# A two-layer graph kernel whose first pass is set apart, with x loaded into the sums

## The edit

The first pass of layer 1 is a copy of the loop's body of its own, begun without the pass count; the loop covers the passes after it. x is loaded straight into `acc` (no zeroing, no `x_part`, no addition), two steps ahead of the windows. A check in floating point looks whether a window begins on a place that isn't loaded by then; if so, the first pass adds into a spare place and one more pass is made. The setup is spread behind the first four steps. The first four gathers read `src_i` directly, and the copies to `idx` run a step ahead. Layer 2's weights are made after the middle stage.

```diff
+        def layer_passes(eng, kind, layer, passing):
+            L = layers[layer]
+            if layer == 0:
+                passing(0)
+            with eng.Fori(1 - layer, load_passes(eng, kind, layer)) as k:
+                eng.wait_ge(L.start, k + layer)
+                passing(k)
...
             def x_load(L, s):
+                first = s.n * (T * D)
                 if not s.fixed or s.n < NF // T:
-                    sp.dma_start(x_part[:, s.u],
+                    sp.dma_start(acc[:, bass.ds(first, T * D)].rearrange("p (t d) -> p t d", d=D),
                                  x[bass.ds(s.n * (T * P), T * P), :].rearrange("(t p) d -> p t d", p=P)).then_inc(L.x_in[s.u], 16)
...
-                    if s.live:
-                        if s.had(RING):
+                    i = s.back(-1)
+                    if i.live and i.had(RING):
...
+                        sp.dma_start(idx[:, i.u], index[:, bass.ds(i.n * T, T)]).then_inc(L.idx_in[i.u], 16)
...
-            nc.gpsimd.memset(acc[:, 0:HALF_ACC], 0.0).then_inc(acc_zero, 1)
+            nc.gpsimd.memset(acc[:, NF * D:DUMP + WC], 0.0).then_inc(tail_zero, 1)
...
+                    direct = s.fixed and s.n < RING
+                    if not direct:
+                        pool.wait_ge(L.idx_in[s.u], s.copies(16))
...
+                        at = index[:, s.n * T + t:s.n * T + t + 1] if direct else idx[:, s.u, t:t + 1]
...
-            pool.wait_ge(ready, 1)
-            gathers(layers[0], 0, x)
+            pool.wait_ge(src_in, 16)
+            gathers(layers[0], 0, x, src_i)
...
-            act.activation(rest_acc, zero[:, 0:1].broadcast_to([P, rest_acc.shape[1]]), ACT.Copy).then_inc(acc_zero, 1)
-            act.wait_ge(ready, 1)
...
+            def make_places():
+                dve.wait_ge(span_in, 32)
...
+            def find_early():
+                done(dve.tensor_scalar(wide[:], iota_i[:, 0:ET], P * WIN - T, None, ALU.bitwise_and))
+                done(dve.tensor_copy(ahead[:], wide[:]))
+                done(dve.tensor_tensor(ahead[:], low_f[:], ahead[:], ALU.subtract))
+                for e0, e1, w in edge_tiles_by_window:
+                    done(dve.tensor_scalar(ahead[:, e0:e1], ahead[:, e0:e1], float(w - T * (1 + X_AHEAD)), None, ALU.add))
+                done(dve.tensor_reduce(early_f[:], ahead[:, 0:LOADED * T], AX.X, ALU.max))
+                done(dve.tensor_scalar(early[:], early_f[:], 0.5, None, ALU.is_ge))
...
+            def make_sources():
...
+            def count_passes():
...
+                done(dve.tensor_tensor(passes0[0:1], passes[0:1], early[0:1], ALU.add))
...
+                dve.nop().then_inc(ready, 1)
+            between = (make_places, find_early, make_sources, count_passes)
...
-                def add_x(s):
...
-                    dve.scalar_tensor_tensor(to, x_part[:, s.u].rearrange("p t d -> p (t d)"), first_pass[:, 0:1],
-                                             to, ALU.mult, ALU.add).then_inc(L.x_added, 1)
+                def wait_for_x(s):
+                    last = s.fixed and s.n >= LOADED
+                    x_of = Step((QUADS - 1) // RING, (QUADS - 1) % RING, QUADS) if last else s.back(-X_AHEAD)
+                    dve.wait_ge(L.x_in[x_of.u], x_of.uses(16))
...
+                    if first_pass and s.fixed and s.n < len(between):
+                        between[s.n]()
...
+            for c in range(NB):
+                to = w1 if c == 0 else wt
...
+                dve.tensor_tensor(to[:], v1[:, c].unsqueeze(1).broadcast_to([P, 2 * B, D]),
+                                  comp[:, :, c:c + 1].broadcast_to([P, 2 * B, D]), ALU.mult).then_inc(w1_made, 1)
...
             edge_sums(layers[1], 1)
```

More of the change, by code:

```diff
@@ L73, in uses, with copies @@
         return (self.turn + self.past * per_pass + (1 - ago)) * each
+    def copies(self, each):
+        per_pass = (self.total - self.u - 1) // RING
+        return (self.turn + self.past * per_pass) * each
 def window(s):
@@ L128, in two_layer_rgcn @@
     LAST = (NT - 1) * D
+    DUMP = (NT + WIN - 1) * D
     assert R == A * B and A == 4 and ET % T == 0 and D * 2 == P
@@ L167, in two_layer_rgcn @@
         span = sb("span", [P, 2, ET], I32)
-        wide = sb("wide", [P, ET], I32)
         widest = sb("widest", [P, 1], I32)
         passes = sb("passes", [P, 1], I32)
+        passes0 = sb("passes0", [P, 1], I32)
+        early = sb("early", [P, 1], I32)
+        early_f = sb("early_f", [P, 1])
+        up = sb("up", [P, 2])
+        next_off = sb("next_off", [1, ET])
         off0 = sb("off0", [1, QUADS, T], I32)
@@ L219, in two_layer_rgcn @@
         shown = sb("shown", [P, RING, NG * D])
+        low_f = dense[:, 0, 0:ET]
+        wide = dense[:, 1, 0:ET].bitcast(I32)
+        ahead = dense[:, 2, 0:ET]
+        off_f = dense[0:1, 3, 0:ET]
         square_of_x1 = rows[:].rearrange("p (i r) t d -> p i (r t d)", i=2)
@@ L225, in two_layer_rgcn @@
         last_x1 = [shown[:, r] for r in range(RING)]
-        last_x1 += [x_part[:, 2 * r:2 * r + 2].rearrange("p i t d -> p (i t d)") for r in range(2)]
+        last_x1 += [spare[:, r] for r in range(2)]
         last_x1 += [w0[:].rearrange("k p b o -> k (p b o)")]
@@ L237, in two_layer_rgcn @@
         src_in = sem("src_in")
-        acc_zero = sem("acc_zero")
-        zero_made = sem("zero_made")
+        tail_zero = sem("tail_zero")
         made = sem("made")
+        types_in = sem("types_in")
+        drow_in = sem("drow_in")
+        mask_made = sem("mask_made")
+        lohi_made = sem("lohi_made")
+        ident_made = sem("ident_made")
+        is_b_made = sem("is_b_made")
+        src_h_made = sem("src_h_made")
+        w1_made = sem("w1_made")
         c_dve = sem("c_dve")
@@ L329, in two_layer_rgcn @@
         LAST_STORES = len(last_x1) + 1
-        X_LAG = 4
-        HALF_ACC = NT // 2 * D
+        X_AHEAD = 2
+        LOADED = QUADS - 1 - X_AHEAD
         def dense_tiles(s):
@@ L344, in load_passes @@
         def load_passes(eng, kind, layer):
-            count = passes1 if layer else passes
-            return nc.values_load(count[0:1, 0:1], engines=[kind], min_val=1, max_val=-(-NT // WINDOWS[0][1]) + layer,
+            eng.wait_ge(ready, 1)
+            count = passes1 if layer else passes0
+            return nc.values_load(count[0:1, 0:1], engines=[kind], min_val=1, max_val=-(-NT // WINDOWS[0][1]) + 1,
                                   skip_runtime_bounds_check_because="a span of node tiles over WIN")
@@ L418, in edge_loads, with step @@
             def edge_loads(L, layer, index):
-                passes_r = load_passes(sp, mybir.EngineType.SP, layer)
-                def step(s):
-                    if s.live:
-                        if s.had(RING):
[L424 to L427, removed]
+                def step(s, x_too):
+                    i = s.back(-1)
+                    if i.live and i.had(RING):
+                        for h in range(2):
+                            sp.wait_ge(L.rows_in[i.u][h], i.uses(8 * T, ago=1))
+                            sp.sem_inc(held["sp"], 1)
+                        sp.dma_start(idx[:, i.u], index[:, bass.ds(i.n * T, T)]).then_inc(L.idx_in[i.u], 16)
                     m = s.back(L.turn_lag)
@@ L441, in step @@
                         show_loads(s.back(SHOW_LOAD_LAG))
[L442 to L445, removed]
+                    if x_too and m.live:
                         x_load(L, m)
@@ L448, in step @@
                     if c.live:
+                        if c.fixed and c.n == 0 and layer == 0:
+                            sp.wait_ge(is_b_made, B)
                         if c.had(RING):
@@ L454, in step, with passing @@
                         show_stores(s.back(SHOW_STORE_LAG))
[L456 to L459, removed]
+                def passing(k):
+                    x_too = layer == 0 and isinstance(k, int)
+                    pipeline(sp, QUADS, SHOW_STORE_LAG if layer else L.turn_lag + 1, lambda s: step(s, x_too), k,
+                             head=L.head, cuts=SHOW_CUTS if layer else ())
                     if layer == 1:
@@ L465, in edge_loads @@
                         sp.sem_inc(held["sp"], 1)
-            sp.wait_ge(ready, 1)
+                layer_passes(sp, mybir.EngineType.SP, layer, passing)
             sp.wait_ge(src_in, 16)
@@ L509, in _, with gathers @@
                 nc.gpsimd.memset(part_rows[r:r + 1], 1.0).then_inc(bias_made, 1)
-            def gathers(L, layer, table):
-                passes_r = load_passes(pool, mybir.EngineType.Pool, layer)
+            def gathers(L, layer, table, index):
                 def gather(s):
@@ L522, in gather @@
                     for t in range(T):
+                        at = index[:, s.n * T + t:s.n * T + t + 1] if direct else idx[:, s.u, t:t + 1]
                         nc.gpsimd.indirect_dma_start(
                             out=rows[:, s.u, t], out_offset=None, in_=table,
```

(183 more changed lines are left out.)

77 lines of the change are left out of this document (18 added, 59 removed).

## What the kernel has to compute

```python
h = jnp.maximum(_layernorm(x, axis=-1), 0.0)
msg = sum(h[src] * (etype == r)[:, None] @ W0[r] for r in range(16))
x = x + jax.ops.segment_sum(msg, dst, num_segments=50000)
h = jnp.maximum(_layernorm(x, axis=-1), 0.0)
W1 = jnp.einsum('rb,bio->rio', w_comp, weight)
msg = (h @ W1[etype])[src]
x = x + relu(jax.ops.segment_sum(msg, dst, num_segments=50000) + h_bias + h @ loop_weight)
```

## Where the time went without the edit

| what | value |
|---|---|
| median of 3 runs | 1272.29 us (1271.49 to 1273.11) |
| the profiled execution | 1271.76 us, span 1270.0 us |
| VectorE (DVE) busy | 1137.0 us (90%) |
| TensorE (PE) busy | 1109.4 us (87%) |
| ScalarE (ACT) busy | 989.7 us (78%) |
| GpSimd (POOL) busy | 854.7 us (67%) |

### One profiled run, no edit

The page is one execution under the profiler, slowest core; times in us unless marked ns, Lnnn a source line. Parts: engine busy times, 40 slices in busy tenths (PEclk is TensorE's granted clock), DMA queues, the critical chain, the costliest instruction groups (busy, mean ns, idle before and its releaser), DMA issues.

```text
span 1270.0 us, 42881 instructions
## 1 busy us (share of the span) xinstructions
PE 1109.4 (87%) x11073; PEld 958.6 (75%) x11085; DVE 1137.0 (90%) x3196; ACT 989.7 (78%) x3140; POOL 854.7 (67%) x916
## 2 busy tenths in 40 slices
PE   0499999999999999998588689999999999999994
PEld 0387777787878877887477578888888888888884
DVE  6699999999999999999899558888888998889996
ACT  4788888888888888774488557777778888888994
POOL 6777767776766667660577577777777777767750
PEclk9999999999999999999799989999999999999997
DMA  3344444444444444440366533355454555556676
GB/s 91 84 98 102 100 99 96 97 99 95 94 96 92 92 93 93 90 94 14 127 259 250 202 82 78 79 114 126 95 115 114 125 117 121 120 124 139 164 161 148
DMA packets 272231, 145.33 MB, mean 114 GB/s; under 512 B 189361, under 2 KB 240689, under 8 KB 272148
## 3 DMA queue, kind: packets, MB, share of 16 engines
q1 hardware_dynamic: 237172, 116.23, 33.8%
q0 software_dynamic: 25088, 25.74, 12.8%
q10 hardware_dynamic: 9888, 2.41, 0.9%
HBM read 104.55 MB, written 38.89 MB: 113 GB/s over the span
## 4 chain that ended last, share of the span: by engine, by line
DVE 30%; issue 24%; PE 12%; ACT 9%; POOL 9%; DVEq 6%; SPq 5%; DMA 3%; ACTq 0%; POOLq 0%
POOL rows L523 9%; PE ps_y L586 8%; DVE msg L895 6%; DVE acc L944 5%; DVE masked L880 4%; DVE hot L916 3%; ACT twice L715 3%; SPq L435 3%; ACT scratch L697 3%; ACT scratch L682 2%; DVE sums L1079 2%; PE ps_w L602 2%; DVEq L970 2%; DMA rows<-h_dram,idx 1%; PE ps_t L575 1%
## 5 line engine op out<-in xcount | busy, mean ns | idle before, releaser
L586 PE MATMUL ps_y<-w,masked 128*128 128x256 f32 x3136 | 723.6, 384 | 30.8 <-DVE msg L895 28.5
L586 PEld LDWEIGHTS ps_y<-w,masked 128*128 128x128 f32 x3136 | 582.8, 191 | 127.1 <-DVE msg L895 52.1
L523 POOL DMA_INDIRECT rows<-in_x,idx x392 | 383.9, 979 | 170.5 <-issue 126.8
L523 POOL DMA_INDIRECT rows<-h_dram,idx x392 | 379.8, 969 | 133.3 <-issue 126.0
L944 DVE TENSOR_TENSOR acc<-ps_w,acc 128x128 f32 (+2 forms) x784 | 264.3, 337 | 30.3 <-PE ps_w L602 7.8
L880 DVE TENSOR_TENSOR masked<-ps_t,mask 128x512 f32<-128x512 f32 x392 | 267.5, 683 | 21.6 <-PE ps_t L575 19.1
L895 DVE COPY_PREDICATED msg<-sel,ps_y 128x256 f32<-128x256 uint8 x588 | 257.4, 438 | 28.4 <-DVE msg L895 18.8
L602 PE MATMUL ps_w<-msg,hot 128*128 128x64 bf16 x2176 | 214.6, 193 | 8.0 <-DVE acc L944 8.0
L715 ACT ACTIVATE twice<-rows,shift,rstd 128x128 f32<-128x128 f32 x392 | 161.5, 482 | 76.9 <-DVE shift L871 69.8
L602 PE MATMUL ps_w<-low,hot 128*128 128x64 bf16 x2176 | 214.4, 192 | 0.0
L602 PE MATMUL ps_w<-rest,hot 128*128 128x64 bf16 x2176 | 214.3, 193 | 0.0
(11 more groups left out here) (99 smaller groups left out, 1103.8 us busy)
## 6 DMA issues: line engine op xcount, KB each, us to landing
mask<-mask_dram SPq DMA_DIRECT2D x784, 64.0 KB
x_dram<-acc SPq DMA_DIRECT2D x49, 256.0 KB, 2.0
h_dram<-shown SPq DMA_DIRECT2D x49, 256.0 KB, 2.0
x_part<-in_x SPq DMA_DIRECT2D x97, 128.0 KB
dense<-x_dram SPq DMA_DIRECT2D x42, 256.0 KB
out<-dense SPq DMA_DIRECT2D x42, 256.0 KB
rows<-in_x,idx POOLq DMA_INDIRECT x392
rows<-h_dram,idx POOLq DMA_INDIRECT x392
```

Of the source, the lines that this page charges most:

```text
L523: nc.gpsimd.indirect_dma_start(out=rows[:, s.u, t], out_offset=None, in_=table, in_offset=bass.IndirectOffsetOnAxis(ap=idx[:, s.u, t:t + 1 ...
L586: mm = pe.matmul(ps_y[s.u % 2][:, t].rearrange("e b o -> e (b o)"), masked[:, s.u % 2, p, t * P:t * P + P], weights(p), start=(p == 0), st ...
```

## Timing with the edit

The kernel now needs 40.7% more time.

The changed kernel took 1790.57 us (median of 4 runs, 1789.14 to 1791.42) beside 1272.16 us for the kernel before: a ratio of 1.4073, 95% interval 1.4049 to 1.4098. It is slower by 518.4 us.

A forecast was written before the change was run, and what follows sets the result against it. It took VectorE to hold the first pass, with gathers and TensorE close behind. Steps 20 us plus start 16 minus 2 for unused code gave 34 us: 1238 us, 8 times in 10 between 1222 and 1254.

The forecast's parts named there:

- 2 us for engines stepping over the second pass's unused code: Between layer 1's first pass and the middle stage: engines skip the unused later pass, a cost of 2 us.
- the strongest way to a slower kernel: Layer 1: an edge window reaches unloaded x, forcing a second pass of about 530 us, 1,770 us total; held unlikely, slower 0.04.
- The start: Before the first chosen message: first gather at 6 us, setup between four steps, message at about 43 instead of 59: 16 us.
- The 8.67 us: Start of the kernel: time by which all source indices, the gathers' only need, were said to be there.
- Each step: Layer 1's 98 steps: x's addition, 0.477 us, goes, but gathers and TensorE stand close behind; 0.2 us a step, 20 us.
- its waits, 0.24 us a step: TensorE in layer 1's steps: 17.7 us of waits before its products over 72.75 steps, beside 95.08 of 100 us busy.
- Layer 2's weights: Turn between layers: 15 VectorE operations, 11 us, move to where VectorE rested 4.63 us and again afterwards; counted as free.

## Afterwards

### Why the prediction was wrong

The main cause of the 518 us is a pass of layer 1 that nobody needs. The change sets the first pass apart and leaves the later ones to a loop from 1 to the pass count; the count is 1, and the loop's body runs once all the same. In the trace that pass takes 554.7 us (VectorE's last sum at 572.1 us in the first pass, at 1126.8 us in the second). With the loop left out the kernel took 1232.9 us against 1272.3 before and 1790.6 with it; with a branch ahead of the loop that enters it only for a count over 1, 1237.8 us. That the count isn't 2 because of the new test on early windows was shown twice: with the test left out of the count the time stayed at 1789.0 us, and with the test in it the branch went round the loop. And the kernel before, with its loop made to run from 0 to 0, took 1273.75 us and gathered as much as ever: with start and end equal, 0 and 0 there, 1 and 1 here, the loop ran its body once.

The step that failed is a small one in the forecast's sum: "2 us for engines stepping over the second pass's unused code". It took for granted that a loop with nothing to do is stepped over, and no row stood behind the 2 us; the runs showed a whole pass of 554.7 us in their place. The time of the kernel before gave no sign of it, as its loop went from 0 to 1, where both readings of a loop give one pass. Its trace did. These are instructions of VectorE that belong to the line of the loop itself, first in the kernel before, then in the changed one (count, shortest, median and longest in ns, first and last start in us):

```profile
L1002 DVEq COMPARE_BRANCH  x2: 49/49/49, 611.2 to 1258.7; - x2
```

```profile
L387 DVEq MOVE  x3: 36/36/43, 572.6 to 1244.7; - x3
L387 DVEq COMPARE_BRANCH  x2: 49/49/49, 1127.0 to 1777.9; - x2
```

In the kernel before, the two loops compare once each, at 611.2 and 1258.7 us, behind the pass of each layer and not ahead of it. In the changed kernel the loop of layer 1 is set up at 572.6 us and compares for the first time at 1127.0 us, when the needless pass is over.

The forecast did name a second pass as the strongest way to a slower kernel, at 1,770 us, but from another cause, a window on nodes not loaded yet; that cause doesn't occur with this input. That 1,770 lies near the measured 1790.6 is luck: the price of a pass was about right (530 us against 554.7), the reason for it wasn't.

The other steps can be judged by the kernel with the branch, which does what the forecast had in mind. Its span is 1235.4 us, the one before 1270.0. In the kernel before, VectorE's part of layer 1 ends at 610.80 us (609.82 + 0.98), later than the 580 us given with its slices. These are the lines of VectorE's timeline in the kernel before from which the stretches are taken (first chosen message, last sums of layer 1, the middle stage's first line, layer 2's first masked rows):

```profile
59.05 0.43 DVE L895 COPY_PREDICATED msg<-sel,ps_y 128x256 f32<-128x256 uint8 x1
...
609.82 0.98 DVE L944 TENSOR_TENSOR acc<-ps_w,acc 128x256 f32 x2 [0.49 <-PE ps_w L602]
...
611.43 0.69 DVE L1079 TENSOR_REDUCE sums<-acc 128x8 f32<-128x512 f32 x1 [0.41 <-DVE first_pass L1015]
...
732.09 1.29 DVE L880 TENSOR_TENSOR masked<-ps_t,mask 128x512 f32<-128x512 f32 x2 [8.72 <-PE ps_t L575]
```

| stretch on VectorE | before, us | with the branch, us | gain | forecast |
|---|---|---|---|---|
| start to first chosen message | 59.05 | 42.24 | 16.8 | 16 |
| from there to the last sum of layer 1 | 551.75 | 529.53 | 22.2 | 20 |
| to the first line of the middle stage | 0.63 | 3.68 | -3.1 | -2 |
| middle stage, to layer 2's first masked rows | 120.66 | 120.35 | 0.3 | 0 |
| from there to the end | 537.91 | 539.60 | -1.7 | 0 |
| sum | 1270.0 | 1235.4 | 34.6 | 34 |

- The start: the gathers begin at 5.93 us (forecast 6), and the setup between the first four steps holds the first chosen message back to 42.24 us (forecast 43). Right, though two readings behind it were loose. The 8.67 us, taken for the time by which the source indices were there, is the length of VectorE's rest, which ended at 8.81 us, so that no row gave the 6. And the first gather of the kernel before, at 26.51 us, was released by the copy of its indices, which came after the count, and not by the count itself.
- Each step: VectorE lost an operation of 0.477 us, and a step became shorter by 0.23 us (22.2 over 98), less than half. The forecast put 0.2 there, since TensorE was busy 95 of 100 us and could give back only its waits, 0.24 us a step. The size was right; the reason is not what the rows show (below).
- Layer 2's weights, 11 us of VectorE moved to the turn between the layers, cost nothing there: the stretch is as long as before, because VectorE used to rest there, 4.63 us for ScalarE and 8.72 us for the rows that TensorE turns; with the branch 2.13 us of the second rest are left. Right.
- The way round the unused code cost 3.1 us in that place instead of 2. Without the loop VectorE went from the last sum to the middle stage in 0.23 us (571.19 to 571.42), so the way round, with the loading of the count that goes with it, costs 3.5 there.

The last stretch, 1.7 us longer where the forecast had 0, stays open; the runs of the kernel before lay up to 2.9 us apart.

Why a step gained 0.23 us was not isolated by a run, but the rows speak for VectorE itself and not for TensorE. TensorE did not use up its waits: of 17.7 us before its products from 100 to 500 us, 15.7 were left in the changed kernel. VectorE stayed the fullest of the five engines, 391.57 of 400 us in the kernel with the branch (the third busy time):

```profile
100.00:500.00 400.00, 384.29 (x3888) 328.31 (x3887) 391.57 (x1266) 352.18 (x1714) 284.63 (x299) 1.00 0.46 99
```

And these are the last choosing of a step and the next operation on the messages, `rest`, in a step of the kernel before, where the addition of x stands between them, and in a step of the kernel with the branch:

```profile
309.86 0.43 DVE L895 COPY_PREDICATED msg<-sel,ps_y 128x256 f32<-128x256 uint8 x1
310.19 0.48 DVE L931 SCALAR_TENSOR_TENSOR acc<-x_part,first_pass,acc 128x256 f32 x1
310.59 0.42 DVE L901 TENSOR_TENSOR rest<-msg 128x256 f32<-128x256 f32 x1
```

```profile
310.98 0.44 DVE L986 COPY_PREDICATED msg<-sel,ps_y 128x256 f32<-128x256 uint8 x1
311.45 0.43 DVE L992 TENSOR_TENSOR rest<-msg 128x256 f32<-128x256 f32 x1
```

From the start of the choosing to that of `rest` it took 0.73 us before and 0.47 us without the addition: 0.26 us less, about what a step gained, and not 0.477. In these rows the addition starts before the choosing has ended (310.19 against 310.29 us) and `rest` before the addition has (310.59 against 310.67), so that the addition's busy time lies partly under theirs; and `rest`, which in the program waits for the choosing, starts 0.47 us after it where the addition started 0.33 us after it. As far as these rows tell, the forecast's 0.2 us was right by luck.

So the gain was really there: 39 us without the loop, or 35 with the branch. In the changed kernel it is hidden under the 555 us of a pass for nothing.

### What to carry to other kernels

When an iteration is peeled off a loop whose count is known only at run time, ask first what the loop does when nothing is left to it; the time of a kernel whose count was always at least one says nothing about it, but its trace can show whether the loop compares ahead of its body or behind it. Put a branch round the loop, and look in the new profile at the counts of a group that every iteration has (product matmuls, loads): 4704 instead of 3136 says at a glance that there was a pass too many. The busy time of an operation isn't what a step gains without it, even on the fullest engine: here 0.23 us of 0.477. Read it from the starts of the operations around it.

### What the runs showed of the hardware

The branch over the unused code of a pass wasn't free. VectorE rested 3.68 us behind its last sum in the kernel with the branch, waiting for nothing that the profile shows, and 0.24 us in the kernel without the loop; the whole kernels differ by 4.9 us. The chain of work through that rest (start us, us, what; L368 loads the count, L388 is the branch):

```profile
571.92 0.32 DVEq L368
572.24 0.04 issue
572.27 0.06 DVEq L388
572.33 3.01 issue
```

Loading the count, which the kernel without the loop leaves out too, takes 0.32 us and the branch 0.06 us; the other 3.01 us pass behind the branch. A branch after which the program goes straight on cost nothing like it: the compare that ends the loop of layer 1 in the kernel before starts at 611.2 us, and VectorE's next operation at 611.43 us. The instruction queues moved more in the kernel with the branch, first, than in the one without the loop, second:

```profile
q8 instruction: 34, 0.56, 0.2%
q14 instruction: 55, 0.44, 0.1%
```

```profile
q8 instruction: 32, 0.52, 0.2%
q14 instruction: 48, 0.39, 0.1%
```

That points at fetching code as the cause of the 3.01 us, which no run here isolates. The Trainium skill, "Runtime: NRT & Kernel Launch", section "Instruction fetch mechanics", says that a taken branch to a place outside the pages already fetched stalls the engine until the page has come; the 3.01 us behind the branch and the extra packets agree with it. The Trainium skill, "Advanced Engine Details and Errata", section "Control Flow Timing", gives about 108 ns for a compare-and-branch. The trace has 0.06 us for this one; by either figure the branch alone is not what the 3.68 us are made of.
